# Earlier ScalarE copies, idle TensorE columns, one root for h's norm and shorter scatters in a two-part attention and mixture-of-experts kernel

**Profile.** The page is one execution under the profiler, slowest core; times in us unless marked ns, Lnnn a source line. Parts: engine busy times, 40 slices in busy tenths (PEclk is TensorE's granted clock), DMA queues, the critical chain, the costliest instruction groups (busy, mean ns, idle before and its releaser), DMA issues. The chain is left out here.

```text
span 710.0 us, 20642 instructions
## 1 busy us (share of the span) xinstructions
PE 654.0 (92%) x6789; PEld 559.9 (79%) x6790; DVE 506.3 (71%) x1377; ACT 326.6 (46%) x767; POOL 201.4 (28%) x188
## 2 busy tenths in 40 slices
PE   2798998989889889799999999999999999999994
PEld 2576777777677668688898988989889888899873
DVE  3459675989999984887889767667576675676662
ACT  3678665877978633464323323223233232332331
POOL 3000002332523322153354323223133132231344
PEclk9899786999999966999999999999999999999998
DMA  4443424454754616143347233232232331322000
GB/s 152 129 120 119 149 90 152 152 185 143 236 178 136 190 69 216 33 125 63 46 152 164 41 55 56 41 60 46 41 60 37 53 60 31 61 40 53 5 4 1
DMA packets 56039, 66.49 MB, mean 94 GB/s; under 512 B 6480, under 2 KB 51728, under 8 KB 55840
## 3 DMA queue, kind: packets, MB, share of 16 engines
q1 hardware_dynamic: 41552, 48.13, 22.4%
q0 software_dynamic: 14304, 17.32, 13.3%
q10 hardware_dynamic: 112, 0.08, 0.1%
HBM read 41.50 MB, written 25.84 MB: 95 GB/s over the span
## 5 line engine op out<-in xcount | busy, mean ns | idle before, releaser
L1024 ACT ACTIVATE decay_slots<-scores,b_turned 128x256 f32<-128x256 f32 (+1 forms) x312 | 126.6, 461 | 259.6 <-PE scores L1491 259.1
L1491 PE MATMUL scores<-x_slots,w_halves 128*128 128x256 f16 (+1 forms) x1872 | 207.3, 268 | 0.7 <-issue 0.7
L1491 PEld LDWEIGHTS scores<-x_slots,w_halves 128*128 x1872 | 177.9, 98 | 22.9 <-issue 1.1
L630 POOL DMA_INDIRECT expert_rows<-xf_rows,slot_i x64 | 70.6, 1104 | 248.1 <-issue 121.7
L1505 PE MATMUL pv<-w_halves,decay_slots 128*128 x912 | 103.1, 273 | 0.1
L653 POOL DMA_INDIRECT out_rows<-v_centred_and_one,row_ids x40 | 63.4, 1586 | 126.6 <-DVE v_centred_and_one L2073 106.0
L1505 PEld LDWEIGHTS pv<-w_halves,decay_slots 128*128 128x128 f16 x912 | 88.9, 98 | 11.1 <-issue 0.4
L1505 PE MATMUL gate_bank<-w_halves,q_and_k_halves 128*128 x864 | 97.5, 273 | 0.0
L653 POOL DMA_INDIRECT out_rows<-work,row_ids x38 | 60.2, 1585 | 126.9 <-DVE work L2073 109.8
L1505 PEld LDWEIGHTS gate_bank<-w_halves,q_and_k_halves 128*128 128x128 f16 x864 | 84.3, 98 | 10.1
L1239 PEld LDWEIGHTS pv<-v_centred_and_one,decay_slots 128*128 128x128 f32 x512 | 76.9, 227 | 2.0 <-issue 1.0
(11 more groups left out here) (250 smaller groups left out, 864.5 us busy)
## 6 DMA issues: line engine op xcount, KB each, us to landing
weight_stage<-in_L_ffn_w SPq DMA_DIRECT2D x32, 512.0 KB, 4.0
x_slots<-in_x SPq DMA_DIRECT2D x16, 512.0 KB, 4.3
weight_stage<-expert_rows SPq DMA_DIRECT2D x30, 272.0 KB, 3.1
ctx_slots<-in_ctx SPq DMA_DIRECT2D x8, 512.0 KB, 6.3
out_rows<-x_slots SPq DMA_DIRECT2D x8, 512.0 KB, 5.1
v_centred_and_one<-expert_rows SPq DMA_DIRECT2D x9, 272.0 KB, 3.1
expert_rows<-v_centred_and_one SPq DMA_DIRECT2D x9, 272.0 KB
expert_rows<-xf_rows,slot_i POOLq DMA_INDIRECT x64, 3.4
```

The lines of the kernel that those rows point to most:

```text
L630: pool.indirect_dma_start(table, bass.IndirectOffsetOnAxis(ap=sloti[:, step[1], j, k:k + 1], axis=0), xfn[:, step[1], j, :], None, bounds_ ...
L1024: ins = act.activation(hf[:, f * R:f * R + tr.rows(0)], ps_s[:, q, n * R:n * R + tr.rows(0)], ACT.Gelu, bias=b1T[:, bass.ds(expert, 1), f] ...
L1491: ins = pe.matmul(o, w, xh[:, tr.slot(0) % 2, b, k, 0:tr.rows(0)], start=(n == 0), stop=(n == 3 * KC - 1))
```

**Starting point.**

- time, median of 3 (lowest to highest): 709.4 us (708.68 to 711.72)
- profiled execution's own time: 711.77 us
- its span: 710.0 us
- TensorE busy: 654.0 us, 92%
- VectorE busy: 506.3 us, 71%
- ScalarE busy: 326.6 us, 46%
- GpSimd busy: 201.4 us, 28%
- mean granted TensorE clock: 0.947

**Computes.**

```python
# attention, q = layernorm(x), k = v = ctx
log_f = log_sigmoid(fg);  cs = cumsum(log_f)
log_D = where(tril, cs_i - cs_j, -inf) + ig_j
D = exp(log_D - max_log_D)
C = (q k^T / sqrt(dh)) * D
normalizer = maximum(abs(C.sum(-1)), exp(-max_log_D))
h = (C / (normalizer + EPS)) @ v              # EPS 1e-6
hn = (h - mean(h)) / sqrt(var(h) + LN_EPS)    # LN_EPS 1e-5, per head
x = x + hn * out_w
# experts
xf = layernorm(x)
top2 of softmax(xf @ gate_w), renormalised
y_e = gelu(xf @ w1[e] + b1[e]) @ w2[e] + b2[e]
x = x + sum over the two experts of score * y_e
```

**Change tried.**

- In the list of the first steps, ScalarE runs `v_out(S2, 1)`, `h_out(S1, 2)` and `v_out(S3, 1)` earlier, ahead of exponentials or weight copies.
- In the last step (where there is no step after the next) TensorE gets 27 idle matmuls of 512 columns at six places: 3, 3, 8 and 5 in the last body, 5 and 3 behind it.
- h's norm: with n = normalizer + EPS, the code before took 1/n, var = ssq/(DH n^2) + LN_EPS, a root, and a product with 1/n. Now hv = ssq/DH + LN_EPS n^2, and its inverse root is the factor itself. `exp(-max_log_D)` is capped at 1e20.
- VectorE: three subtractions of `next_a` become one over three copies; `split` writes its middle part in place, one copy less.
- GpSimd: the last four tiles, of one half each, scatter one half instead of two; the waits are counted to suit.

```diff
-    DVE_NEXT, DVE_GATES, DVE_HERE, DVE_LAST, ACT_NEXT, ACT_HERE, ACT_LAST = 11, 2, 11, 8, 1, 1, 1
+    DVE_NEXT, DVE_GATES, DVE_HERE, DVE_LAST, ACT_NEXT, ACT_HERE, ACT_LAST = 11, 2, 8, 8, 1, 1, 1
...
-                    for b in range(R // P):
+                    for b in range(tr.rows(-1) // P):
...
-                    pool.wait_ge(s_add, tr.t * (16 * 2))
+                    halves = max(tr.t - NBIG, 0) if isinstance(tr.t, int) else 0
+                    pool.wait_ge(s_add, tr.t * (16 * 2) - 16 * halves)
...
                     weights_high(S2, 0)
+                    v_out(S2, 1)
                     decay(S1, 2, 0)
-                    v_out(S2, 1)
                     log_sigmoid(S2)
...
                     xf_low(S0, 0)
+                    h_out(S1, 2)
                     weights_high(S2, 2)
                     next_normed(S3, 2)
-                    h_out(S1, 2)
                     turned(S3, 0)
...
                     log_sigmoid(S3)
+                    v_out(S3, 1)
                     weights_high(S3, 0)
                     decay(S2, 2, 1)
                     exp_minus_max(S2)
                     second_gate(S0)
                     x1_guess(S1)
-                    v_out(S3, 1)
                     h_out(S2, 0)
...
-                        pe.wait_ge(s_sp, g * 2 + 2)
+                        pe.wait_ge(s_sp, g + 1)
...
                         decay_args(nxt, 0, 1)
+                    if after is None and nxt is not None:
+                        stream_before(nxt, 0, 3)
...
                         decay_args(nxt, 1, 1)
+                    if after is None and nxt is not None:
+                        stream_before(nxt, 0, 3)
                     if after is not None:
                         centre(after, 1)
                     if nxt is not None:
                         decay_args(nxt, 2, 0)
+                    if after is None and nxt is not None:
+                        stream_before(nxt, 0, 8)
+                    if nxt is not None:
                         scores(nxt, 1)
                         times_v(nxt, 0)
...
                         decay_args(nxt, 3, 0)
+                    if after is None and nxt is not None:
+                        stream_before(nxt, 1, 5)
+                    if nxt is not None:
                         times_v(nxt, 1)
...
                 scores(last, 3)
+                stream_before(last, 2, 5)
                 times_v(last, 2)
...
                 xf_left(sixth, 0)
+                stream_before(last, 3, 3)
                 times_v(last, 3)
...
-                    for r in range(3):
-                        ins = dve.tensor_tensor(acol[:, r, :].rearrange("p (j h) -> p j h", j=SB), gs[:, :, 0, :],
-                                                ps_cs.rearrange("p (j h) -> p j h", j=SB), ALU.subtract)
-                    ins.then_inc(s_a, 1)
+                    gates_i = gs[:, :, 0, :].unsqueeze(1).broadcast_to([P, 3, SB, NH])
+                    sums = ps_cs.rearrange("p (j h) -> p j h", j=SB).unsqueeze(1).broadcast_to([P, 3, SB, NH])
+                    dve.tensor_tensor(acol[:, :, :].rearrange("p r (j h) -> p r j h", j=SB), gates_i, sums,
+                                      ALU.subtract).then_inc(s_a, 1)
...
-                    c.link(dve, dve.tensor_copy(mid[:, :, :], left))
-                    dve.tensor_copy(to[0:G, :, :], mid[0:G, :, :]).then_inc(s_sp, 1)
-                    dve.tensor_tensor(to[G:2 * G, :, :], runs[G:2 * G, :, :], mid[G:2 * G, :, :],
-                                      ALU.subtract).then_inc(s_sp, 1)
+                    c.link(dve, dve.tensor_copy(to[0:2 * G, :, :], left))
+                    rest = to[G:2 * G, :, :]
+                    dve.tensor_tensor(rest, runs[G:2 * G, :, :], rest, ALU.subtract).then_inc(s_sp, 1)
...
-                    c.link(dve, dve.tensor_tensor(nrm[:, :, :], nrm[:, :, :], en[:, step[1], :, :], ALU.max))
+                    c.link(dve, dve.scalar_tensor_tensor(out=nrm[:, :, :], in0=en[:, step[1], :, :], scalar=HUGE,
+                                                         in1=nrm[:, :, :], op0=ALU.min, op1=ALU.max))
                     n = nrm[:, :, :].rearrange("p j h -> p (j h)")
                     c.link(dve, dve.tensor_scalar(n, n, EPS, None, ALU.add))
-                    c.link(dve, dve.reciprocal(rn[:, :], n))
-                    c.link(dve, dve.tensor_tensor(hv[:, :], ssq[:, :], rn[:, :], ALU.mult))
-                    c.link(dve, dve.scalar_tensor_tensor(out=hv[:, :], in0=hv[:, :], scalar=1.0 / DH, in1=rn[:, :],
+                    c.link(dve, dve.scalar_tensor_tensor(out=hv[:, :], in0=n, scalar=LN_EPS, in1=n,
                                                          op0=ALU.mult, op1=ALU.mult))
-                    dve.tensor_scalar(hv[:, :], hv[:, :], LN_EPS, None, ALU.add).then_inc(s_hve, 1)
+                    dve.scalar_tensor_tensor(out=hv[:, :], in0=ssq[:, :], scalar=1.0 / DH, in1=hv[:, :],
+                                             op0=ALU.mult, op1=ALU.add).then_inc(s_hve, 1)
...
                     refine(c, hv[:, :], hy[:, :], ht[:, :])
-                    c.link(dve, dve.tensor_tensor(hy[:, :], hy[:, :], rn[:, :], ALU.mult))
```

More of the change, by code:

```diff
@@ L18 @@
 BIG = 1e30
+HUGE = 1e20
 W_SCALE = 64.0
@@ L133, in build @@
         runs = sb("a_and_running_max", [3 * G, 2, P])
-        mid = sb("middle_part", [2 * G, 2, P], BF16)
         parts = sb("three_parts", [3 * G, 2, 2, P], BF16)
@@ L196, in build @@
         nrm = sb("normalizer", [P, SB, NH])
-        rn = sb("one_over_norm", [P, G])
         hv = sb("h_var", [P, G])
@@ L1633, in running_max @@
                         dve.wait_ge(s_ab, g)
-                        dve.wait_ge(s_sp, g * 2)
+                        dve.wait_ge(s_sp, g)
                     dve.tensor_copy(runs[:, 0, :], ps_aT).then_inc(s_ac, 1)
@@ L1699, in h_norm @@
                                                          op0=ALU.mult, op1=ALU.max))
-                    c.link(dve, dve.tensor_tensor(nrm[:, :, :], nrm[:, :, :], en[:, step[1], :, :], ALU.max))
+                    c.link(dve, dve.scalar_tensor_tensor(out=nrm[:, :, :], in0=en[:, step[1], :, :], scalar=HUGE,
+                                                         in1=nrm[:, :, :], op0=ALU.min, op1=ALU.max))
                     n = nrm[:, :, :].rearrange("p j h -> p (j h)")
                     c.link(dve, dve.tensor_scalar(n, n, EPS, None, ALU.add))
-                    c.link(dve, dve.reciprocal(rn[:, :], n))
-                    c.link(dve, dve.tensor_tensor(hv[:, :], ssq[:, :], rn[:, :], ALU.mult))
-                    c.link(dve, dve.scalar_tensor_tensor(out=hv[:, :], in0=hv[:, :], scalar=1.0 / DH, in1=rn[:, :],
+                    c.link(dve, dve.scalar_tensor_tensor(out=hv[:, :], in0=n, scalar=LN_EPS, in1=n,
                                                          op0=ALU.mult, op1=ALU.mult))
-                    dve.tensor_scalar(hv[:, :], hv[:, :], LN_EPS, None, ALU.add).then_inc(s_hve, 1)
-                    c.end(7)
+                    dve.scalar_tensor_tensor(out=hv[:, :], in0=ssq[:, :], scalar=1.0 / DH, in1=hv[:, :],
+                                             op0=ALU.mult, op1=ALU.add).then_inc(s_hve, 1)
+                    c.end(5)
                 def h_scaled(step):
                     g, c = number(step), c_dh
-                    c.begin(g, 7)
+                    c.begin(g, 5)
                     sq = work[:, :, :].rearrange("p j (h e) -> p (j h) e", h=NH)
```

**Predicted.** The prediction took TensorE to bound the kernel nearly everywhere. Its terms, 3.7 + 2.4 + 4 + 3 + 3 = 16 us less, gave 693.5 us; it took 694.5 us, range 685 to 703 us.

**Outcome.** Faster: a run takes 2.7% less time than it did.

The changed kernel takes 690.43 us (median of 4, 687.97 to 692.38), the one before 709.86 us in the same comparison: 19.4 us less, ratio 0.973, 95% interval 0.9695 to 0.9765. The forecast was 694.5 us, in a range of 685 to 703 us. The profiled execution took 691.71 us, its span is 689.9 us.

A forecast was written before the change was run, and what follows sets the result against it.

The forecast's parts named there:

- The end: Behind the last matmul: dropping the empty second half of the last two tiles' adds on GpSimd saves 3.7 us.
- The copies: First steps: queueing v_out(S3, 1) sooner removes about 2.4 us of TensorE's wait; all the clock there gives 4 us.
- VectorE: Each step: fewer VectorE operations, near 1.1 us; half credited in five bodies as TensorE's shorter waits, 3 us.
- The last step: Clock 0.50 from 254 to 279 us: 27 idle matmuls may hold it, but TensorE still idles before the first tile; 3 us, not 12.

**Why the prediction was right in its sum, and which terms were off.**

The forecast was 694.5 us, one us above what its sum of 16 us less gave; measured were 690.43 us, 4 us below it and within its range of 685 to 703 us.

The main cause of the 19.4 us: three ScalarE copies in the first steps had made TensorE wait 1.28, 1.29 and 2.54 us, and behind those waits TensorE ran for three stretches at 1.2 GHz instead of 2.4 GHz. With the copies queued sooner those waits are gone (what is left there is 0.42 and 0.29 us), and the granted clock is 1.00 from 66 to 120 us. The copies alone gave 9.8 us (ratio 0.984), and taking them out of the full change cost 11.4 us by the medians, 10.0 us by the ratios. That most of it is the clock and not the waits was shown by filling the waits with idle matmuls while the copies stayed late: 7.9 us less. By the fourth step of eight that kernel was 12.0 us ahead, against 16.6 us with the copies moved. (Another execution with the same first steps as the kernel before had only the second and third of the stretches and was 3.1 us sooner there; against it the two gains are 9.0 and 13.5 us.)

The prediction said that TensorE bounds the kernel and that the change pays where it shortens TensorE's waits, lifts its clock or shortens the end. The runs bear that out; sizes were off. Term by term:

- **The end, 3.7 us predicted.** It took 1.85 us, the distance from one add to the next, for the dropped empty half of each of the last two tiles. The time from the end of the last matmul to the end of the span fell from 10.1 to 6.2 us, 3.9 us. Right. The four adds there became two. This was read from the traces; a kernel with that part alone was not run.
- **The copies, 2.4 us for one wait and 4 us for the clock: the step that failed, in size.** It priced one wait of the three at full and put the clock of the whole of the first steps at 4 us, where the trace had some 30 us at 0.50. Measured were 9.8 to 11.4 us instead of 6.4. The three waits (5.1 us together) went, and with each the stretch at half clock behind it (10.2, 6.8 and 13.7 us long in the profiled execution). The Trainium skill, "TensorE: Matmul & The Clock Gate", section "HAM oscillation — how this bites in real kernels", reckons the cost of a gated clock as the gated time times one half. The trace stays somewhat below it: 30.7 us at half clock would give 15.4 us by that rule, an estimate, and filling the waits alone brought the fourth step forward by 12.0 us; against the execution with only the last two stretches (20.5 us, 10.3 us by the rule) it was 9.0 us.
- **What the prediction did not see: later bodies give some back.** With the copies alone, 16.6 us were gained by the fourth step and 9.3 us left by the eighth; the clock had fallen in two later bodies, behind waits of 1.63 and 1.51 us. In the changed kernel it fell for 10 us from about 166 us on, just behind a wait of 1.43 us for ScalarE's normalised x. An earlier TensorE meets ScalarE sooner: its three waits for that tile make 4.3 us from 125 to 255 us, where before it had waited mostly for VectorE's products. It also meets a transfer sooner: 2.34 us of wait for the rows of `ctx` at 109.64 us, which the kernel before does not have (3.08 us without the idle matmuls, at 107.60 us).
- **VectorE, 3 us predicted.** The reasoning was that half of 1.1 us in each of five bodies would reach TensorE. Measured alone, 2.8 us (ratio 0.996, 0.9935 to 0.9985). Right in size, within a wide interval; TensorE's waits for VectorE between 60 and 285 us fell from 9.8 to 6.0 us. The small operations cost by their number more than by their 32 columns: 0.19 us each, where one of 1024 columns took 1.22 us. The Trainium skill, "VectorE: DVE Perf Modes", section "The TRN2 errata — SBUF-src ops pay a fixed extra latency per instruction", has (N + 151) / 0.96 ns for an fp32 addition, held against measurements at N of 512 and 2048; taken down to N = 32 it gives an estimate of 191 ns, and the trace agrees for operations of that size on two tiles (0.19 us).
- **The last step, 3 us predicted.** The prediction said that VectorE, the list of tiles and the reading of the first rows would bound this stretch once the clock held, and that TensorE would stand idle before the first tile. It did, for 3.70 us:

```profile
253.70 1.09 PE L1486 MATMUL turn_bank<-ident,weight_stage 128*128 128x128 f32 x4 [3.70 <-DMA weight_stage<-expert_rows]
```

The mechanism was right, the size too high: the full change takes 690.4 us, and without the 27 idle matmuls 691.6 us, at ratios of 0.973 and 0.9727. The clock fell again within that wait, at about 251.6 us, so the products of the last step and the first layer of the first tile ran at 1.2 GHz all the same, now with three idle matmuls among them (1.5 us in the timeline). Without the idle matmuls TensorE was at half clock from about 235.6 us on for 27 us, came to the rows of the first tile 32.5 us behind the start of the eighth step's VectorE work (its copy of `log_f_sum`) instead of 30.0 us, and yet reached the addition of h to the residual 50.1 us behind it, against 50.2 us with them. Here the rule of one half would be far too high: 10 us less at half clock brought nothing that the runs can tell. TensorE stood 3.70 us for the rows of the first tile, which arrive by DMA; which wait took the 2.5 us that it still was ahead there was not followed.

The terms by their own runs and traces: 9.8 to 11.4 (copies), 2.8 (VectorE), about 1 (idle matmuls), 3.9 (end), 17.5 to 19.1 us, against 19.4 us measured. What is left, 0.3 to 1.9 us, may be what the parts do together; the intervals of the runs, 3 us and more wide, do not tell. The sum of 16 us came near in part by luck: the copies were priced 3 to 5 us too low and the last step 2 us too high.

**What to carry to other kernels.**

A short wait of a busy TensorE has two prices: its own length, and half of the stretch at 1.2 GHz that may follow; here the waits made 5.1 us, and keeping the clock up behind them without ending them brought 9.0 to 12.0 us by the fourth step, 7.9 us in the whole time. Look in the windows for stretches at 0.50 in which TensorE is busy throughout and the other engines are not, find the last wait ahead of each, and end it by queueing its producer sooner. Idle matmuls did the same only where TensorE was the bound behind them; where it ran into a DMA a few us later, they were worth nothing that the runs can tell apart from the noise.

An indirect add with nothing to write still took 1.55 us of GpSimd and stood between two tiles: count such calls wherever they lie behind the last product.

**What the runs showed of the hardware.**

The clock fell from 2.4 to 1.2 GHz behind short waits: 1.28 us, 1.29 us and 2.54 us in the kernel before. It did not fall behind them each time. With only the idle matmuls of the last step added, so with the same code ahead of that wait, it stayed at 1.00 behind the first (1.28 us) and fell behind the second (1.38 us) and the third (2.54 us), and so it did with the copies put back into the changed kernel. Nor does the length of the wait decide alone: the changed kernel stood 2.34 us for a transfer at 109.64 us and kept 1.00 behind it, and fell behind 1.43 us at 165.50 us:

```profile
109.64 0.41 PE L1103 MATMUL scores<-ident,x_slots 128*128 128x128 f32 x2 [2.34 <-DMA ctx_slots<-in_ctx]
...
165.50 0.41 PE L1103 MATMUL scores<-ident,x_slots 128*128 128x128 f32 x2 [1.43 <-ACT x_slots L698]
```

So a profile of one execution shows which waits can cost the clock, and not which will in every run. The time of one kernel varies by 4 us from run to run (687.97 to 692.38 us), and the mean granted clock of the four runs lies between 0.972 and 0.980; the two slower ones have 0.972 and 0.973, the two faster ones 0.977 and 0.980.
